# Involution: taps summed by accumulating DMAs, the middle tap made on GpSimd, four tap sets turned on TensorE

## The chip, the cores and the metric

The program runs on one Trainium2 chip, on all 8 cores at once. Each core computes one image of a batch of 8 and exchanges nothing with the others. The metric is the device time of the slowest core, in microseconds (us). The times of the kernel before are 796.89, 798.03 and 884.05 us, so the median is 798.03 us. The profile is of one execution that took 797.89 us.

Each core has TensorE (PE in the profile, with PEld for its weight loads), VectorE (DVE), ScalarE (ACT), GpSimd (POOL) and SyncE (SP), which issues DMAs. Each engine runs its own instruction list in order and waits on semaphores for the others.

## The reference, cut to what matters

An image is 256 channels of 128 x 128 pixels, in float32. Two layers follow each other, each with a residual and a group normalisation before it:

```python
x = x + involution(_gn(x))
x = x + linear_attention(_gn(x))

def involution(x):                      # 16 groups of 16 channels, 3 x 3 taps
    y = einsum('oc,bchw->bohw', w1, x) + b1          # 256 -> 64 channels
    y = depthwise_conv3x3(y, wd) + bd
    w = (einsum('oc,bchw->bohw', w2, y) + b2).reshape(B, 16, 3, 3, H, W)
    for kh in range(3):
        for kw in range(3):
            out += xp[:, :, :, kh:kh + H, kw:kw + W] * w[:, :, kh, kw][:, :, None]
    return out
```

The sum over the nine taps is what this case is about: each pixel has its own nine weights for each group, and every channel of a group uses them.

## The kernel before, in words

The involution works on blocks of four image rows, 32 blocks, and inside a block on two pairs of rows, 64 pairs in all (`PAIRS`). Pixels of a row lie on the 128 partitions, and the 256 channels lie along the free axis. A ring of eight turned rows (`ring`, in the tile `arena`) holds the normalised input; `prod` (in `arena` too) holds, for four rows, nine products of 256 channels.

For each pair q the stages are:

- TensorE makes the tap weights of the pair in a PSUM bank (`weights`: one bf16 matmul for the biases at L1239, then four float32 ones at L1249, which the trace shows as eight instructions).
- VectorE multiplies weights and input in four instructions (`products`): three taps (the row above), three taps (the row below), the middle tap alone at L929, and two taps (the sides). The three others are all at L906.
- GpSimd adds the three taps below to the three above (L429, 1536 elements a partition) and one side tap on top (L433, 512 elements).
- TensorE turns the results back to channels on partitions and sums them in PSUM, with shifts by one pixel in the turning matrix (`turned`, L1255). There are five tap sets of a pair: three sums (`gather`, 12 transposes) and two single products (`gather_last`, 8 transposes).
- ScalarE adds the mean and writes the result (`add_mean`, L559), and later sums squares of it for the next normalisation (`sum_x1`, L573).

For the next block TensorE meanwhile makes y (`y_of`, L1165; `y_rest`, L1186), the turned input (`fill`, L1205, two a block) and the depthwise convolution (`depthwise`, L1220). ScalarE copies these out of PSUM (`y_high_out` and `y_low_out`, L531; `xt_out`, L552; `y2_out`, L539) and normalises the rows three blocks ahead (`normalise`, L505).

The order on each engine is written out by hand, in a function `step(s, par)` of each engine that is run for the blocks s = -1 to 31. No scheduler moves anything. Semaphores of the stretch: `w_ready` (weights), `mult_two` and `mult_done` (VectorE), `sum_two` and `sum_done` (GpSimd), `last_used` and `inv_ready` (TensorE has read its operands), `xt_evac` (a pair of ring rows is there), `y_high` and `y_evac`, `x1_done` and `x1_summed` (ScalarE). After the involution a short stretch of small instructions makes the second normalisation, and then the attention stage runs.

Of the kernel before, what the change touches and what calls it, by code (L numbers as in the profile page):

```python
# [24 lines left out]
ALU = mybir.AluOpType  # L25
ACT = mybir.ActivationFunctionType

P = 128
# [13 lines left out]
MIDDLE = (TAPS - 1) * GROUPS  # L42
ROW_W = MIDDLE + 2 * GROUPS

W2_PARTS = ((0, KW), (2, KW), (1, KW - 1), (1, None))
W2_SIZES = [2 * GROUPS * (n or 2) for _, n in W2_PARTS]

# [36 lines left out]

BIAS_ROWS = 96
# [9 lines left out]
def two_block_kernel(nc, x, consts_in, b2, bv, inside_in, wk_in, bk, wq_in, wv_in, out, x_store, wq_store):  # L95
# [3 lines left out]
    with ExitStack() as ctx:  # L99
# [54 lines left out]
        b2_mid = sb("b2_mid", [1, 2, GROUPS])  # L154
        gn_std = sb("gn_std", [P, 2])
# [19 lines left out]
        sums = [place[:, :].rearrange("p (s k c) -> p s k c", s=2, k=KW), prod[:, 2:BR, 2 * KW:TAPS, :]]  # L175
# [93 lines left out]
        mult_two = sem("mult_two")  # L269
        mult_done = sem("mult_done")  # L270
        sum_two = sem("sum_two")
        sum_done = sem("sum_done")
        end_first = sem("end_first")
        end_middle = sem("end_middle")
# [50 lines left out]
        def row_pair(rows, first_row, second_row):  # L325

            step = second_row - first_row
            end = second_row + (1 if step > 0 else -1)
            return rows[:, first_row:end if end >= 0 else None:step, :]

# [87 lines left out]
        def _(pool):  # L418
            def involution():
                def add_products(s, pair):  # L420


                    rows, total = slice(2 * pair, 2 * pair + 2), sums[pair]

                    pool.wait_ge(mult_two, 2 * s + pair + 1)
                    if pair == 0 and s > 0:

                        pool.wait_ge(inv_ready, BR * (s - 1) + 2)
                    nc.gpsimd.tensor_tensor(total, prod[:, rows, 0:KW, :], prod[:, rows, 2 * KW:TAPS, :], ALU.add).then_inc(sum_two, 1)  # L429

                    pool.wait_ge(mult_done, 2 * s + pair + 1)
                    pool.wait_ge(sum_two, 2 * s + pair + 1)
                    nc.gpsimd.tensor_tensor(total[:, :, 0, :], total[:, :, 0, :], prod[:, rows, KW, :], ALU.add).then_inc(sum_done, 1)  # L433

                for q in range(PAIRS - 1):
                    add_products(q // 2, q % 2)
# [54 lines left out]
        def _(act):  # L491
# [49 lines left out]

            def xt_out(b, par, f):

                if 2 * b - 2 + f > 0:

                    act.wait_ge(mult_done, 2 * b - 2 + f)
                if b == 0 and f == 0:
# [6 lines left out]
            def add_mean(s, pair):  # L554

                q = 2 * s + pair
                act.wait_ge(inv_ready, 2 * q + 2)
# [981 lines left out]
```

## Time and profile before

| | |
|---|---|
| median of the runs | 798.03 us |
| profiled execution, its time and its span | 797.89 us, 795.9 us |
| loads and first normalisation, until VectorE's first product | 0 to 83.6 us |
| involution, first product to last | 83.6 to 417.2 us |
| second normalisation and attention | the rest |
| busy in 120 to 400 us: PE, DVE, POOL, ACT | 280.0, 276.0, 254.5, 196.9 us |

Starts and durations are in us from the first instruction. VectorE's, ScalarE's and GpSimd's instructions overlap a little with the next (the next starts before the last one's end is written), so what an instruction takes of its engine is the distance from its start to the next start; its own duration counts where another engine waits for its result. The chain of waits gives TensorE's time in that way already.

### The profile page before, as it was taken

Reading aid. Unit: us, or ns where it says so; the run is one execution under the profiler, and the core shown is the slowest. Engines: PE = TensorE matmul, PEld = TensorE weight load, DVE = VectorE, ACT = ScalarE, POOL = GpSimd, SP = SyncE. Lnnn points to the kernel's source line nnn. Section 1 sums busy time; section 2 is a strip of 40 time slices with the busy share of each in tenths; the row PEclk is TensorE's granted clock in tenths of the full one; section 3 lists DMA queues with packets and bytes.
Section 4 is the critical chain, followed back from the end, with each engine's and each line's share of the span. In section 5 each row is a group of like instructions: output and inputs, shape, how many; then the busy total and the mean of one; then the engine's idle time right before and its main releaser. Section 6 shows DMA issues by size and latency. Waiting matters only on the chain.

```text
span 795.9 us, 15366 instructions; the slowest of 8 cores (791.9 to 795.9 us)
## 1 busy us (share of the span) xinstructions
PE 710.9 (89%) x5758; PEld 589.2 (74%) x5758; DVE 669.1 (84%) x927; ACT 547.4 (69%) x1129; POOL 465.6 (58%) x272
## 2 busy tenths in 40 slices
PE   1006899999999999999996999999999999999997
PEld 0003799999999999999984777777777677777775
DVE  4776799999999999999997999999998455555555
ACT  0001477776666667777654877788888899999994
POOL 0500599999999999999972443334442354445543
PEclk9999999999999999999999999999999999999999
DMA  8990000000000000000005788888889366555663
GB/s 248 323 326 26 2 1 2 2 1 2 1 2 1 1 2 1 1 2 1 2 1 124 172 182 182 190 182 173 187 182 207 111 207 211 190 194 200 212 201 117
DMA packets 109680, 86.97 MB, mean 109 GB/s; under 512 B 70692, under 2 KB 87976, under 8 KB 109608
## 3 DMA queue, kind: packets, MB, share of 16 engines
q1 hardware_dynamic: 109608, 86.01, 39.5%
q8 instruction: 46, 0.75, 0.4%
q14 instruction: 26, 0.21, 0.1%
HBM read 35.39 MB, written 33.82 MB: 87 GB/s over the span
## 4 chain that ended last, share of the span: by engine, by line
PE 64%; DVE 21%; issue 5%; SPq 4%; DMA 3%; ACT 1%; DVEq 1%; POOLq 0%; POOL 0%; ACTq 0%
PE ps L1255 17%; PE ps L1379 10%; PE ps L1220 8%; PE ps L1428 7%; PE ps L1249 6%; DVE arena L1005 5%; DVE ps L1012 5%; DVE arena L984 5%; PE ps L1165 4%; SPq L350 4%; PE ps L1205 3%; DMA X<-x_in 3%; PE ps L1440 3%; DVE arena L996 3%; DVE arena L906 2%
## 5 line engine op out<-in xcount | busy, mean ns | idle before, releaser
L906 DVE TENSOR_TENSOR arena<-ps,arena 128x1536 f32<-128x1536 f32 (+1 forms) x192 | 296.0, 1573 | 10.8 <-PE ps L1249 6.1
L429 POOL TENSOR_TENSOR place<-arena 128x1536 f32<-128x1536 f32 x32 | 110.9, 3466 | 59.8 <-DVE arena L906 59.8
L442 POOL TENSOR_TENSOR arena<-arena 128x512 f16<-128x512 f32 x64 | 74.3, 1161 | 118.3 <-DVE arena L996 118.3
L452 POOL TENSOR_TENSOR arena<-arena 128x512 f32<-128x512 f32 x64 | 81.2, 1269 | 98.7 <-ACT arena L686 98.7
L1255 PE MATMUL ps<-consts,arena 128*128 128x128 f32 x912 | 115.7, 275 | 1.2 <-DVE arena L906 1.2
L429 POOL TENSOR_TENSOR arena<-arena 128x1536 f32<-128x1536 f32 x31 | 107.9, 3479 | 9.5 <-DVE arena L906 9.4
L1255 PEld LDWEIGHTS ps<-consts,arena 128*128 128x128 f32 x912 | 100.9, 141 | 14.0 <-issue 12.8
L1359 PE MATMUL ps<-arena 128*128 128x258 f16 x768 | 96.0, 274 | 7.0 <-DVE arena L1018 1.2
L1348 PE MATMUL ps<-wk_parts,arena 128*128 128x256 f16 x768 | 95.4, 275 | 4.7 <-POOL arena L442 4.7
L1359 PEld LDWEIGHTS ps<-arena 128*128 128x128 f16 x768 | 69.0, 96 | 33.7 <-DVE arena L1018 23.0
L1379 PE MATMUL ps<-arena,place 128*128 128x512 f16 x384 | 88.4, 379 | 0.0
L1348 PEld LDWEIGHTS ps<-wk_parts,arena 128*128 128x128 f16 x768 | 75.3, 98 | 15.7 <-POOL arena L442 5.9
L1090 DVE TENSOR_TENSOR X<-ps,X 128x1024 f32<-128x1024 f32 x31 | 38.0, 1225 | 53.0 <-PE ps L1440 53.0
L1220 PE MATMUL ps<-y,wdiag 128*128 128x256 f16 x576 | 68.5, 273 | 1.1 <-ACT y L531 0.9
L638 ACT ACTIVATE arena<-arena 128x512 f32<-128x512 f32 x64 | 40.3, 630 | 37.4 <-DVE arena L1005 37.4
L1379 PEld LDWEIGHTS ps<-arena,place 128*128 128x128 f16 x384 | 37.5, 98 | 37.9
L1249 PEld LDWEIGHTS ps<-consts,y 128*128 128x128 f32 x512 | 64.0, 192 | 0.7
L552 ACT COPY arena<-ps 128x512 f32<-128x512 f32 x64 | 36.8, 577 | 39.8 <-PE ps L1205 39.8
L559 ACT ACTIVATE X<-ps,gn_mean 128x256 f32<-128x256 f32 x126 | 58.2, 468 | 8.7 <-PE ps L1255 8.7
L1249 PE MATMUL ps<-consts,y 128*128 128x96 f32 (+1 forms) x512 | 64.1, 268 | 0.0
L1428 PE MATMUL ps<-arena 128*128 128x132 f32 x512 | 63.0, 276 | 0.1
L1220 PEld LDWEIGHTS ps<-y,wdiag 128*128 128x128 f16 x576 | 56.2, 98 | 8.0 <-ACT y L531 1.5
(160 smaller groups left out, 1363.7 us busy)
## 6 DMA issues: line engine op xcount, KB each, us to landing
x_store<-arena SPq DMA_DIRECT2D x64, 256.0 KB, 2.5
arena<-x_store SPq DMA_DIRECT2D x64, 256.0 KB, 3.1
out_dram<-X SPq DMA_DIRECT2D x31, 512.0 KB, 3.0
X<-x_in SPq DMA_DIRECT2D x13, 1024.0 KB, 25.6
X<-x_in SPq DMA_DIRECT2D x6, 512.0 KB, 16.1
arena<-arena SPq DMA_TRANSPOSE x64, 3.1
consts<-consts_in SPq DMA_DIRECT2D x1, 616.0 KB
out_dram<-X SPq DMA_DIRECT2D x2, 256.0 KB, 2.1
```

What stands on the lines that cost most here:

```text
L429: nc.gpsimd.tensor_tensor(total, prod[:, rows, 0:KW, :], prod[:, rows, 2 * KW:TAPS, :], ALU.add).then_inc(sum_two, 1)
L442: nc.gpsimd.tensor_tensor(x_parts[:, u % X_SLOTS, 1, :, :, :].rearrange("p t h m -> p (t h m)"), xs[:, u % 2, :, :, :].rearrange("p t h m ...
L452: nc.gpsimd.tensor_tensor(q_sb[:, par, h, :], q_sb[:, par, h, :], q_act[:, par, h, :], ALU.add).then_inc(q_ready, 1)
L559: ins = nc.scalar.activation(X[:, h, bass.ds(q * 2 * COLS, 2 * COLS)], ps[:, INV_BANK + pair, h * 2 * COLS:(h + 1) * 2 * COLS], ACT.Identi ...
L906: return nc.vector.tensor_tensor(prod[:, r:r + 2, tap:tap + taps, :].rearrange("p r k (g c) -> p r k g c", c=GC), weight[:, :, weights_at: ...
L1220: ins = mm(ps[:, Y2_BANK, 0:2 * COLS].rearrange("p (r c) -> p r c", r=2), wdiag[:, tap_part, e, kw, :], y_slots(y_part, 2 * b + e)[:, :, k ...
L1249: ins = mm(into, y2[:, par, pair, KW - 1 - kw:KW - 1 - kw + COLS], columns, start=False, stop=(n is None))
L1255: return mm(ps[:, INV_BANK + r // 2, o:o + P], source, turns[:, KERNEL_COLS[k % KW], :], start=start, stop=stop, is_transpose=True)
L1348: ins = mm(z, x_parts[:, u % X_SLOTS, xp, t, h, :], wk_parts[:, wp, h, :], start=(h == 0 and xp == 0 and wp == 0), stop=(h == 1 and xp == 1))
L1359: ins = mm(ps[:, KX_BANK + h, 0:HALVES * XT_READ].rearrange("p (i m) -> p i m", i=HALVES), k_parts[:, par, kp, t, h * P:(h + 1) * P], xt_p ...
L1379: ins = mm(z, wq_parts[:, wp, ih, h * P:(h + 1) * P], q_parts[par][xp][:, :, ih, :], start=(xp == 0 and wp == 0 and ih == 0), stop=(xp == ...
L1428: ins = mm(ps[:, NUM_BANK + c, h * NUM_COLS:(h + 1) * NUM_COLS], q_sb[:, par, h, c * P:(c + 1) * P], kv_w[:, h, :], start=True, stop=True)
```

## The change

Per pair of rows, the work is dealt out anew:

- ScalarE copies the weights of the middle tap from PSUM to a small SBUF tile `w_mid` (`middle_out`, 64 elements a partition), and signals `mid_copied`.
- GpSimd multiplies the middle tap from it (`multiply_middle`), adds the two side taps to two of the three taps above (`add_products`), and then issues a DMA that adds the three taps below to the three above, in SBUF (`accum_op=ALU.add`). Such a DMA is issued from GpSimd's queue. The sums lie in three buffers in turn (`SUM_BUFS`), each with a semaphore `sum_landed`.
- VectorE makes eight taps in four instructions: two side taps, two taps above, one tap above, three taps below. The taps above are written straight into the buffer of sums.
- TensorE turns four tap sets: the middle product (`gather_direct`, 4 transposes) and three sums (`gather_sum`, 12). The weights lie in another order, and take three float32 matmuls where there were four.
- The orders of TensorE's and ScalarE's `step` change, and the last two pairs are turned by a new function `last_step` without DMAs.

The heart of the diff:

```diff
-W2_PARTS = ((0, KW), (2, KW), (1, KW - 1), (1, None))
+W2_PARTS = ((0, KW), (2, KW), (1, TAP_ROWS))
...
-        sums = [place[:, :].rearrange("p (s k c) -> p s k c", s=2, k=KW), prod[:, 2:BR, 2 * KW:TAPS, :]]
+        sums = [prod[:, 2:BR, 0:KW, :], place[:, :].rearrange("p (s k c) -> p s k c", s=2, k=KW), prod[:, 0:2, 0:KW, :]]
...
+                def multiply_middle(q):
+                    pool.wait_ge(mid_copied, q + 1)
+                    pool.wait_ge(xt_evac, q + 1)
+                    if q >= 2:
+                        pool.wait_ge(last_used, q - 1)
+                    here, r = q % 4 * 2, q % 2 * 2
+                    nc.gpsimd.tensor_tensor(halves_first(prod[:, r:r + 2, 2 * KW - 1, :]),
+                                            w_mid[:, q % 2, :, :, :].unsqueeze(4).to_broadcast([P, 2, 2, GROUPS, GC // 2]),
+                                            halves_first(ring[:, here:here + 2, :]), ALU.mult).then_inc(mid_done, 1)
+                def add_products(q):
+                    r, total = q % 2 * 2, sums[q % SUM_BUFS]
+                    pool.wait_ge(mult_side, q + 1)
+                    nc.gpsimd.tensor_tensor(total[:, :, 0:2, :], total[:, :, 0:2, :], prod[:, r:r + 2, KW:2 * KW - 1, :], ALU.add).then_inc(add_done, 1)
+                    pool.wait_ge(mult_done, q + 1)
+                    pool.wait_ge(add_done, q + 1)
+                    nc.gpsimd.dma_start(total.rearrange("p r k c -> p r (k c)"), prod[:, r:r + 2, 2 * KW:TAPS, :].rearrange("p r k c -> p r (k c)"),
+                                        accum_op=ALU.add).then_inc(sum_landed[q % SUM_BUFS], 16)
...
+            def middle_out(q):
+                act.wait_ge(w_ready, q + 1)
+                if q >= 2:
+                    act.wait_ge(mid_done, q - 1)
+                nc.scalar.copy(w_mid[:, q % 2, :, :, :], middle_weights(q % 2)).then_inc(mid_copied, 1)
...
+                    def sides():
+                        if q >= 2:
+                            dve.wait_ge(add_done, q - 1)
+                        return multiply(prod[:, r:r + 2, KW:2 * KW - 1, :], KW - 1, 2, here)
+                    def wait_total():
+                        if q >= SUM_BUFS:
+                            dve.wait_ge(inv_ready, 2 * (q - 2))
+                    def below():
+                        if q >= 2:
+                            dve.wait_ge(sum_landed[(q - 2) % SUM_BUFS], 16 * ((q - 2) // SUM_BUFS + 1))
...
+                            dve.wait_ge(xt_evac, q + 2)
+                        return multiply(prod[:, r:r + 2, 2 * KW:TAPS, :], KW, 1, here + 1)
...
+                    sides()
+                    wait_total()
+                    multiply(total[:, :, 0:2, :], 2, 0, above).then_inc(mult_side, 1)
+                    multiply(total[:, :, 2:KW, :], 1, 0, above, first=2)
+                    below().then_inc(mult_done, 1)
...
+                def gather_sum(q):
+                    pe.wait_ge(sum_landed[q % SUM_BUFS], 16 * (q // SUM_BUFS + 1))
+                    turn_rows(INV_BANK + q % 2, sums[q % SUM_BUFS], (0, 1, 2), stop=True).then_inc(inv_ready, 2)
```

TensorE's list, one block of the middle of the involution, before (`arena`/`place` hold products and sums; L1255 turns, L1239 and L1249 make weights, L1165 and L1186 make y, L1205 fills, L1220 is the depthwise convolution):

```order
L1165 MATMUL ps<-xn,consts 64x256 [waits y_evac,xn_ready]
L1255 MATMUL ps<-consts,arena 128x128 [waits mult_done]
L1186 MATMUL ps<-y,neg_ident 128x256 [waits y_high]
L1255 MATMUL ps<-consts,arena 128x128 [waits sum_done]
L1205 MATMUL ps<-consts,xn 128x128 [waits xt_evac]
L1220 MATMUL ps<-y,wdiag 128x256 [waits y2_evac,y_evac]
L1255 MATMUL ps<-consts,arena 128x128 [waits mult_done,x1_done]
L1239 MATMUL ps<-b_parts,inside_bf 128x320 [waits mult_done,y2_evac]
L1249 MATMUL ps<-consts,y 128x2x3x16 x2
L1255 MATMUL ps<-consts,place 128x128 [waits sum_done]
L1239 MATMUL ps<-b_parts,inside_bf 128x320 [waits mult_done]
```

And now (L1333 turns, L1317 and L1324 make weights, L1242 and L1263 make y, L1282 fills, L1297 is the depthwise convolution):

```order
L1242 MATMUL ps<-xn,consts 64x256 [waits y_evac,xn_ready]
L1282 MATMUL ps<-consts,xn 128x128 [waits xt_evac]
L1333 MATMUL ps<-consts,arena 128x128 [waits mid_done]
L1263 MATMUL ps<-y,neg_ident 128x256 [waits y_high]
L1333 MATMUL ps<-consts,arena 128x128 [waits sum_landed0]
L1297 MATMUL ps<-y,wdiag 128x256 [waits y2_evac,y_evac]
L1333 MATMUL ps<-consts,arena 128x128 [waits mid_done,x1_done]
L1317 MATMUL ps<-b_parts,inside_bf 128x384 [waits mid_copied,mult_done,y2_evac]
```

The rows show the first instruction of each step of the block: the first fill has moved ahead of the first turning, the turnings wait for other semaphores, and the weights of a pair wait for `mid_copied` as well.

ScalarE's list, one block, before (L531 is y's two halves, L552 the ring copy, L559 the mean, L539 y2, L505 the normalisation, L573 the squares):

```order
L531 ACTIVATE y<-ps,consts 128x2x128 [waits y2_mm,y_mm]
L531 ACTIVATE y<-ps,consts 128x2x128 [waits y_less]
L552 COPY arena<-ps 128x512 [waits xt_mm,mult_done]
L559 ACTIVATE X,stats<-ps,gn_mean 128x256 [waits inv_ready]
L539 ACTIVATE y<-ps,consts,w_scale 128x2x128 [waits y2_mm]
L505 ACTIVATE xn<-X,gn_shift,gn_rstd 128x512 [waits xt_mm]
L552 COPY arena<-ps 128x512 [waits xt_mm,mult_done]
L573 ACTIVATE unread,stats<-X,gn_neg 128x512 [waits x1_done]
L559 ACTIVATE X,stats<-ps,gn_mean 128x256 [waits inv_ready]
```

And now (L582 copies the middle tap's weights, L565 is y's halves, L595 the ring copy, L607 the mean, L573 y2, L539 the normalisation, L622 the squares):

```order
L582 COPY w_mid<-ps 128x64 [waits mid_done,w_ready]
L565 ACTIVATE y<-ps,consts 128x2x128 [waits y2_mm,y_mm]
L595 COPY arena<-ps 128x512 [waits xt_mm,mid_done,mult_done]
L565 ACTIVATE y<-ps,consts 128x2x128 [waits y_less]
L607 ACTIVATE X,stats<-ps,gn_mean 128x256 [waits inv_ready]
L573 ACTIVATE y<-ps,consts,w_scale 128x2x128 [waits y2_mm]
L595 COPY arena<-ps 128x512 [waits xt_mm,mid_done,mult_done]
L582 COPY w_mid<-ps 128x64 [waits mid_done,w_ready]
L539 ACTIVATE xn<-X,gn_shift,gn_rstd 128x512 [waits xt_mm]
L607 ACTIVATE X,stats<-ps,gn_mean 128x256 [waits inv_ready]
L622 ACTIVATE unread,stats<-X,gn_neg 128x512 [waits x1_done]
```

Each row is the first of its step (the mean, the normalisation and the squares are two instructions each). The normalisation, a mean and the squares now stand one behind the other between the copy of the first pair's middle weights and that of the second pair's, and y's first half comes after them.

GpSimd's list now, one pair:

```order
L448 TENSOR_TENSOR arena<-w_mid,arena 128x2x2x128 [waits last_used,xt_evac,mid_copied]
L458 TENSOR_TENSOR arena<-arena 128x2x512 [waits mult_side]
L463 DMA arena<-arena 128x2x768 [waits add_done,mult_done]
```

Two adds of 1536 and 512 elements stood there before; now a multiplication of 512, an add of 1024 and the DMA.

## Rows read from the trace of the kernel before

**Rows 1.** The page's first line: the profiled execution's span.
```profile
span 795.9 us, 15366 instructions; the slowest of 8 cores (791.9 to 795.9 us)
```

**Rows 2.** Busy time by engine, 120 to 400 us: the stretch, its length, each engine's busy.
```profile
120.00:400.00 280.00, 280.00 (x2493) 257.27 (x2492) 276.00 (x216) 196.88 (x512) 254.47 (x109) 1.00 0.01 1
```

**Rows 3.** The chain of waits, 230 to 242 us: start, us, engine, tile, line, count.
```profile
231.05 1.01 PE ps L1165 x8
232.06 1.02 PE ps L1255 x8
233.09 0.11 PE ps L1186
233.20 1.31 PE ps L1255 x12
234.51 0.44 PE ps L1205 x4
234.95 1.98 PE ps L1220 x18
...
237.36 0.87 PE ps L1255 x8
238.23 0.14 PE ps L1239
238.37 0.84 PE ps L1249 x8
...
241.50 0.57 PE ps L1165 x3
```

**Rows 4.** The timeline of VectorE, 84 to 110 us: start, us, line, instruction, count, [idle].
```profile
83.60 3.42 DVE L906 TENSOR_TENSOR arena<-ps,arena 128x1536 f32<-128x1536 f32 x2 [6.15 <-PE ps L1249]
86.94 0.68 DVE L929 TENSOR_TENSOR arena<-ps,arena 128x512 f32<-128x512 f32 x1
87.54 4.54 DVE L906 TENSOR_TENSOR arena<-ps,arena 128x1024 f32<-128x1024 f32 x3
92.00 0.68 DVE L929 TENSOR_TENSOR arena<-ps,arena 128x512 f32<-128x512 f32 x1
```

**Rows 5.** The timeline of GpSimd, 235 to 250 us.
```profile
241.12 1.28 POOL L433 TENSOR_TENSOR arena<-arena 128x512 f32<-128x512 f32 x1
242.75 3.47 POOL L429 TENSOR_TENSOR place<-arena 128x1536 f32<-128x1536 f32 x1 [0.36 <-DVE arena L906]
```

**Rows 6.** The timeline of ScalarE, 235 to 258 us.
```profile
237.43 1.51 ACT L505 ACTIVATE xn<-X,gn_shift,gn_rstd 128x512 f32<-128x512 f32 x2
238.84 0.57 ACT L552 COPY arena<-ps 128x512 f32<-128x512 f32 x1
239.31 0.72 ACT L573 ACTIVATE unread<-X,gn_neg 128x512 bf16<-128x512 f32 x1
...
240.91 0.45 ACT L559 ACTIVATE X<-ps,gn_mean 128x256 f32<-128x256 f32 x1
...
241.72 0.20 ACT L559 ACTIVATION_READ_ACCUMULATOR X<-ps,gn_mean 128x1 f32 x1
242.56 0.48 ACT L531 ACTIVATE y<-ps,consts 128x256 f16<-128x256 f32 x1 [0.65 <-PE ps L1165]
```

**Rows 7.** Groups of instructions by line and form, 120 to 400 us: busy, mean ns.
```profile
L532 ACT ACTIVATE y<-ps,consts 128x128 f16<-128x128 f32 x1 | 0.4, 370 | 1.0 <-PE ps L1165 1.0
```

**Rows 8.** The page's DMA issues (KB each, us to landing), and its GB/s in 40 slices.
```profile
GB/s 248 323 326 26 2 1 2 2 1 2 1 2 1 1 2 1 1 2 1 2 1 124 172 182 182 190 182 173 187 182 207 111 207 211 190 194 200 212 201 117
...
x_store<-arena SPq DMA_DIRECT2D x64, 256.0 KB, 2.5
...
out_dram<-X SPq DMA_DIRECT2D x31, 512.0 KB, 3.0
```

**Rows 9.** The timeline 396 to 428 us: a DMA issue, and VectorE's wait for ScalarE's last squares.
```profile
419.39 0.22 DVE L958 TENSOR_REDUCE x_before<-stats 128x2 f32<-128x64 f32 x1 [1.07 <-ACT unread L573]
419.60 0.37 SPq L379 DMA_DIRECT2D place<-wv_in  x1
```

More of the change, by code:

```diff
@@ L419, in involution @@
             def involution():
[L420 to L436, printed above, removed]
+                def multiply_middle(q):
[15 more added lines that the diff above has]
+                                        accum_op=ALU.add).then_inc(sum_landed[q % SUM_BUFS], 16)
+                for q in range(PAIRS - 2):
+                    multiply_middle(q)
+                    add_products(q)
+                multiply_middle(PAIRS - 2)
+                multiply_middle(PAIRS - 1)
             def attention():
@@ L590, in step @@
                 def step(s, par):
+                    if s == 0:
+                        middle_out(0)
+                    if s >= 0:
+                        middle_out(2 * s + 1)
                     if ahead(s, 1):
                         y_high_out(s + 1)
+                    if ahead(s, 1) and s >= 0:
+                        xt_out(s + 1, 1 - par, 0)
+                    if ahead(s, 1):
                         y_low_out(s + 1)
@@ L924, in products @@
-                    if s > 0 and pair == 1:
-                        dve.wait_ge(inv_ready, row - 2)
-                    multiply(2 * KW, KW, KW * GROUPS, here + 1).then_inc(mult_two, 1)
-                    middle = nc.vector.tensor_tensor(
-                        prod[:, r:r + 2, 2 * KW - 1, :].rearrange("p r (g c) -> p r g c", c=GC // 2),
-                        weight[:, :, MIDDLE:ROW_W].unsqueeze(3).to_broadcast([P, 2, 2 * GROUPS, GC // 2]),
-                        ring_rows(here).rearrange("p r (g c) -> p r g c", c=GC // 2), ALU.mult)
@@ L1233, in weights @@
                         pe.wait_ge(mult_done, 2 * s + pair - 1)
+                        pe.wait_ge(mid_copied, 2 * s + pair - 1)
                     if s == 0 and pair == 0:
                         pe.wait_ge(std_ready, 1)
[L1237 to L1239 removed]
+                    both = tap_weights(pair)
@@ new lines, in step, with last_step @@
+                    fill(s + 1, 1 - par, 1)
+                    gather_direct(2 * s)
+                    weights(s + 1, 1 - par, 0)
+                    if before:
+                        gather_sum(2 * s - 1)
+                def last_step(q):
+                    gather_middle(q, END_BANKS[0])
+                    gather_side(q)
+                    gather_sum(q - 2)
+                    gather_first(q)
+                    gather_below(q).then_inc(end_gathered, 1)
+                    gather_first(q + 1, start=True)
+                    gather_sum(q - 1)
+                    gather_middle(q + 1, END_BANKS[1])
+                    gather_side(q + 1)
+                    gather_below(q + 1).then_inc(inv_ready, 4)
```

235 lines of the change are left out of this document (120 added, 115 removed).

## The prediction

> **What bounds the kernel now.** I read the busy time of the steady stretch first, then the chain of waits in it, then the timelines of the engines that the change touches. From 120 to 400 us TensorE is busy all of the time and VectorE 276.0 of 280 us [rows 2]; GpSimd has 25 us left and ScalarE 83 us. Two engines look full, and the chain of waits says which one sets the pace: it never leaves TensorE, and a block (two pairs of rows) takes 241.50 - 231.05 = 10.45 us [rows 3]. The pieces of a block add up to that: y 1.01, eight transposes 1.02, y's rest 0.11, twelve transposes 1.31, fill 0.44, depthwise 1.98, fill 0.44, eight transposes 0.87, weights 0.14 + 0.84, twelve transposes 1.31, weights 0.98 [rows 3] (the second fill and the second twelve are like the first). VectorE comes close behind. Its pitches, start to start, are (86.94 - 83.60)/2 = 1.67 us for 1536 elements, 0.60 for 512, and 92.00 - 87.54 - 2 x 1.67 = 1.12 for 1024 [rows 4], so a pair takes 5.06 and a block 10.12 us. The reader is to see that taking work from TensorE alone gains at most 0.33 us a block, and that the change takes it from both.
>
> **What each engine needs for a block after the change.**
>
> - *TensorE.* Five tap sets become four: 8 transposes less, at 0.87/8 = 0.109 us. One float32 matmul less for each pair is two instructions, at 0.84/8 = 0.105 us, four in a block. 10.45 - 0.87 - 0.42 = 9.16 us.
> - *VectorE.* 1.67 + 2 x 1.12 + 0.60 = 4.51 us a pair, 9.02 a block.
> - *GpSimd.* 512 elements take 1.28 us and 1536 take 3.47 [rows 5], hence 2.14 ns an element, and 2.37 us for the add of 1024. The multiplication of 512 I put at 1.28, as it has two inputs too. With 0.05 us for the wait on its own add this is 3.70 us a pair, and the DMA's issue comes on top, call it D. D stands in GpSimd's order, between one pair's add and the next pair's multiplication, so it is paid in full. A block is 7.40 + 2D.
> - *The accumulating DMA.* It moves 128 x 1536 x 4 bytes = 786 KB a pair, in a stretch in which the DMA engines are nearly idle (1 or 2 GB/s, rows 8).
> - *ScalarE.* Two small copies more. A 128-element ACTIVATE takes 0.37 us [rows 7], a 256-element one 0.48 [rows 6], so 64 elements take about 0.31, of which 0.09 overlaps with the next instruction: 0.22 of the engine, 0.44 a block, where 83 us in 280 were free. Its busy share hides it. Its order doesn't, as follows.
>
> **The loop that I expect to set the pace.** In the new order ScalarE does, behind the weights of a block's first pair: copy of the middle weights 0.22, normalisation 1.41 (237.43 to 238.84), mean 1.06 (240.91 to 241.92, and 0.05 because the next instruction waits for its result), squares 1.60 (239.31 to 240.91), copy of the middle weights 0.22, and y's first half 0.48 [rows 6]. Signals add about 0.05 each at both ends: y ended at 241.50 + 1.01 = 242.51 on TensorE and ScalarE began at 242.56 [rows 3, 6]. Together 5.10 us. Only then can TensorE go on at y's rest: 0.11, twelve transposes 1.31, depthwise 1.98, fill 0.44, four transposes 0.44, and the next weights, 0.14 + 6 x 0.105 = 0.77, whose results are seen some 0.1 us after the last is issued: 5.15 us. Then the loop is closed. It takes 10.25 us. In the kernel before, y's two halves stood ahead of everything and the normalisation, the squares and two means were spread over the block, and ScalarE waited for TensorE there; now TensorE waits for ScalarE, about 1.1 us a block, in front of y's rest. The gain of 1.3 us on TensorE shrinks to 10.45 - 10.25 = 0.20 us.
>
> **The unknown prices.** No DMA is issued by GpSimd in this trace. From below, D is the 0.37 us of a DMA issue on SP's queue [rows 9]. From above: the DMA has 256 contiguous runs of 3 KB to read and to write; if GpSimd spent on each of 1024 items (four a run) what it spends on an element, D were 2.37 us, and with 512 items (a read and a write) it were 1.28 us [rows 5]. I take 1.28, since one item for each read and each write is what the DMA needs at least. GpSimd then needs 9.96 us a block, below 10.25, and this is the term with the least room: it holds up to D = (10.25 - 7.40)/2 = 1.42. The Trainium skill ("GPSIMD Engine Reference", section 4) says that a pair of GpSimd's own cores writes the descriptors of such a DMA; no row here shows it.
>
> For the transfer, 256 KB land in 2.5 us and 512 KB in 3.0 [rows 8], so 2.0 us plus 0.5 for each 256 KB: 3.5 us for 768 KB if the add costs nothing. If reading the target as well doubles the part that grows, 5.0 us. If two reads and one write share the 326 GB/s of the loads [rows 8], 7.2 + 2.0 = 9.2 us. I take 5.0 and, with D, 6.3 us from the end of a pair's products to landing. VectorE needs the landing for the three taps below two pairs on, that is 2 x 5.12 - 1.67 = 8.6 us later, and TensorE turns the sum 7 to 8 us later; so it is hidden, and cover is 2.3 us. The Trainium skill ("Collectives: The Full Stack", the bandwidth ceiling in part 3) has an add in the DMA at half the rate of a copy, since it needs two reads, 31 GB/s an engine for a copy; an estimate by it is 3.2 us for 16 engines and 786 KB, plus the fixed part, which would leave the pace as it is. No row here shows it.
>
> **The sum.** 31 blocks x 0.20 = -6.2 us. The last block has no such loop behind it and goes at VectorE's pace, -1.1. The first product waits for the copy of the middle weights, +0.4. After the last product twelve transposes remain instead of eight, +0.4. And ScalarE's last squares wait for the mean of the last but one pair, with squares of a whole block still to do behind it; VectorE already waited 1.07 us for them [rows 9], and I put this at +1.5. Total -5.0 us, attention unchanged. The profiled execution took 797.89 us, with a span of 795.9 [rows 1]; 797.9 - 5.0 = **792.9 us**, and the median of the runs was 0.1 us above the profiled one: 793 us. Of this kernel, 2% is about what a measurement can tell from no change; -0.6% is within.
>
> **Rivals.**
>
> - *The issue on GpSimd takes over (slower).* The place is GpSimd's queue, the price 2 x 31 = 62 us for each us of D above 1.42. D = 1.7 gives 793 + 17 = 810 us; D = 2.37 gives 793 + 59 = 852. Over 2% slower (814 us) begins at D = 1.76. For it: 9.96 of 10.25 us is already a tight sum, and a multiplication with a repeated operand may cost more than an add. Against: the low bound is far off. Chance 0.27, of which 0.20 lies beyond 814 us.
> - *The landing is late.* VectorE then sits in front of the three taps below. Beyond 8.6 us each us costs 1 us a block, 31 us in all; 10 us give 793 + 43 = 836 us. If a transfer occupies the DMA engines for 7.2 us, a block takes 14.4 us and the kernel some 920. For it: the upper bound lies there. Against: the middle value has 2.3 us of cover. Chance 0.10, nearly all beyond 814.
> - *The loop over ScalarE doesn't close* (the squares or the mean leave room that I don't see), and D is below 1.0. Then TensorE's 9.16 us, with some 0.15 where the array changes its width behind y (1.02 against 0.87 us for eight transposes, rows 3), give 31 x 1.15 = 36 us less: about 760 us. With D = 1.28, GpSimd's 9.96 give 783. For it: VectorE and TensorE both get the room. Against: the durations of the loop are all in the trace. Chance 0.10.
> - *My forecast*, with both covers holding: 0.53, its own range 788 to 798.
>
> **The numbers.** Predicted 793 us. Faster by over 2% (below 782): the third rival, 0.10. Slower by over 2%: 0.20 + 0.09 = 0.29. Within 2%: the rest, 0.61. The range leaves out the 760s (0.09) and the far ends of D and of the landing (about 0.10): 786 to 838 us.
>
> **What the profile after would show.** The chain of waits crosses between TensorE and ScalarE, with the block at 10.2 to 10.3 us and TensorE idle about 1.1 us a block at y's rest, released by ScalarE. VectorE idles about 1.2 us a block. GpSimd is nearly full and waits little for the first two taps above. If GpSimd is full without a gap, its order sets the pace and D is (block - 7.4)/2. If VectorE's idle time stands in front of the three taps below, released by a DMA, the landing is late. TensorE busy throughout with a block near 9.3 us would prove the loop wrong.

## The result: slower, and the profile after

The changed kernel takes 804.4 us (median of four runs, 803.53 to 804.7). The kernel before, run between them, takes 798.89 us. The ratio is 1.0067, with a 95% interval of 1.0048 to 1.0087: slower by 0.7%, little but more than the interval allows for noise, where I forecast 793 us, a little faster. Single executions can fall in a slower state, with some cores at a lower granted clock (884.05 us once for the kernel before), and the ratios leave these out. The profiled execution took 804.7 us with a span of 802.9, against 795.9 in [rows 1].

The page of the changed kernel, with its chain by engine and its new DMA queue (packets, MB, share of 16 engines; then KB each and us from issue to landing):

```profile
span 802.9 us, 14924 instructions; the slowest of 8 cores (797.4 to 802.9 us)
...
q0 software_dynamic: 16864, 48.76, 34.2%
...
POOL 36%; PE 25%; DVE 20%; issue 10%; SPq 4%; DMA 3%; ACT 2%; POOLq 1%; DVEq 1%; ACTq 0%
...
arena<-arena POOLq DMA_DIRECT2D x41, 768.0 KB, 6.6
...
place<-arena POOLq DMA_DIRECT2D x21, 768.0 KB, 6.4
```

GpSimd leads the chain, in which it had a share of 0% before. Busy time from 120 to 400 us, in the columns of [rows 2] (PE, PEld, DVE, ACT, POOL, clock, DMA share, GB/s):

```profile
120.00:400.00 280.00, 261.34 (x2178) 223.04 (x2177) 248.11 (x217) 205.92 (x568) 249.89 (x162) 1.00 0.85 152
```

TensorE fell from 280.0 to 261.3 us and VectorE from 276.0 to 248.1. The work left both, as planned, and neither bounds the kernel now. The DMA engines, nearly idle in [rows 8], are busy 85% of the time. The chain of waits (start, us, what), which was all TensorE in [rows 3]:

```profile
234.67 1.18 POOL place L463
235.85 1.11 POOL arena L448
236.96 2.35 POOL arena L458
239.31 0.03 issue
239.33 0.02 POOLq L462
239.35 0.49 issue
239.84 0.04 POOLq L446
239.88 1.18 POOL arena L463
```

From 230 to 252 us it never leaves GpSimd: DMA 1.18, multiplication 1.11, add 2.33 to 2.35, and then 0.56 to 0.58 us between the end of the add and the DMA that waits for it. That is 239.88 - 234.67 = 5.21 us a pair. Over the whole involution, the 2nd to the 62nd DMA start at 94.10 and 407.37 us, 313.3/60 = 5.22 us a pair. Before, it was 10.45/2 = 5.22 [rows 3]. So one bound was exchanged for another of the same height.

The waits in the same stretch (who, for whom: us in total, times, longest):

```profile
DVE arena L956 <- DMA arena<-arena: 22.5, 25, 2.5
POOL arena L463 <- POOL arena L458: 20.3, 36, 0.9
PEld ps L1263 <- ACT y L565: 15.0, 26, 0.9
POOL place L463 <- POOL place L458: 9.7, 17, 0.9
DVE arena L956 <- DMA place<-arena: 9.0, 17, 1.0
```

Three candidates stand side by side: GpSimd waiting for its own add (30.0 us), VectorE waiting for the landing (31.5 us), and TensorE waiting for ScalarE at y's rest (15.0 us, the loop of my forecast). A table of waits can't say which of them sets the pace.

**Where the 7.0 us of span went.** Slowest core against slowest core:

| stretch | before | after | difference |
|---|---|---|---|
| start to VectorE's first product | 83.60 | 83.33 | -0.3 |
| first product to the end of the last | 333.6 | 336.45 | +2.9 |
| last product to the reduction behind the last squares | 2.21 | 5.16 | +2.95 |
| the rest, attention for the most part | 376.5 | 378.0 | +1.5 |

The pace cost nothing and gained nothing; the end of the involution costs nearly six microseconds on this core. The other cores lost less: from the first product to the end of the last it is 333.6 us on every core before, and 335.0 to 336.6 us on the eight cores after; from there to the reduction it is 4.75 to 5.16 us. Here it is, VectorE first (start, us, line, instruction, count, idle before):

```profile
408.63 1.76 DVE L956 TENSOR_TENSOR arena<-ps,arena 128x1536 f32<-128x1536 f32 x1 [1.60 <-DMA arena<-arena]
415.23 4.55 DVE L956 TENSOR_TENSOR arena<-ps,arena 128x1536 f32<-128x1536 f32 x3 [4.84 <-PE ps L1333]
...
424.94 0.22 DVE L1035 TENSOR_REDUCE x_before<-stats 128x2 f32<-128x64 f32 x1 [2.80 <-ACT unread L622]
```

TensorE:

```profile
405.47 0.66 PE L1333 MATMUL ps<-consts,arena 128*128 128x128 f32 x4 [0.17 <-ACT X L607]
409.74 9.72 PE L1333 MATMUL ps<-consts,arena 128*128 128x128 f32 x60 [3.60 <-POOL arena L448]
```

And TensorE's granted clock (first of the last three numbers) in the same place, by stretches of 2 us:

```profile
408.00:410.00 2.00, 0.26 (x1) 0.27 (x2) 1.37 (x1) 0.00 (x0) 2.00 (x3) 0.75 0.53 94
410.00:412.00 2.00, 2.00 (x11) 2.00 (x11) 0.39 (x1) 0.00 (x0) 0.71 (x1) 0.50 1.04 186
412.00:414.00 2.00, 2.00 (x11) 2.00 (x10) 0.00 (x0) 0.00 (x0) 0.00 (x0) 0.50 0.66 117
414.00:416.00 2.00, 2.00 (x12) 2.00 (x11) 0.77 (x1) 0.84 (x4) 0.00 (x0) 0.54 0.00 0
416.00:418.00 2.00, 2.00 (x21) 2.00 (x20) 2.00 (x2) 0.48 (x3) 0.00 (x0) 1.00 0.00 0
```

`last_step` begins with the middle product of pair 62, which GpSimd makes late, because the DMA of pair 61 stands ahead of it. TensorE sits idle for 3.60 us, and then the granted clock is 0.50 to 0.54 (1.2 of 2.4 GHz) from 410 to 416 us; about eleven matmuls start in each 2 us there, against 21 from 416 to 418. In the kernel before it was 1.00 in each of these stretches. The last three products of VectorE wait 4.84 us for those slow transposes. Behind them ScalarE is late with its last squares by 2.80 us, against 1.07 in [rows 9].

### The profile page after: what moved, and what is told of

Its sections match the earlier page's. It is cut to its first block, busy times and chain, and to the rows that moved or that the text cites. A ratio compares the mean times of both kernels' runs of the same rounds, so it can differ in the third digit from the quotient of the medians.

```text
span 802.9 us, 14924 instructions; the slowest of 8 cores (797.4 to 802.9 us)
## 1 busy us (share of the span) xinstructions
PE 695.8 (87%) x5398; PEld 555.4 (69%) x5398; DVE 635.4 (79%) x925; ACT 557.5 (69%) x1193; POOL 456.3 (57%) x334
## 4 chain that ended last, share of the span: by engine, by line
POOL 36%; PE 25%; DVE 20%; issue 10%; SPq 4%; DMA 3%; ACT 2%; POOLq 1%; DVEq 1%; ACTq 0%
POOL arena L458 12%; PE ps L1464 10%; POOL arena L448 9%; PE ps L1513 7%; POOL place L458 6%; POOL arena L463 6%; DVE arena L1082 5%; DVE ps L1089 5%; DVE arena L1061 4%; SPq L370 4%; PE ps L1525 3%; DMA X<-x_in 3%; POOL place L463 3%; DVE arena L1073 3%; PE ps L1333 1%
## 5 line engine op out<-in xcount | busy, mean ns | idle before, releaser
L956 DVE TENSOR_TENSOR arena<-ps,arena 128x1024 f32<-128x1024 f32 (+2 forms) x212 | 258.6, 1279 | 48.1 <-DMA arena<-arena 26.2
L448 POOL TENSOR_TENSOR arena<-w_mid,arena 128x512 f32<-128x512 f32 x64 | 97.5, 1532 | 47.5 <-ACT w_mid L582 47.5
L1333 PE MATMUL ps<-consts,arena 128*128 128x128 f32 x812 | 109.6, 279 | 9.8 <-DMA arena<-arena 5.8
L458 POOL TENSOR_TENSOR arena<-arena 128x1024 f32<-128x1024 f32 x41 | 115.0, 2806 | 1.3 <-DVE arena L956 1.3
L1333 PEld LDWEIGHTS ps<-consts,arena 128*128 128x128 f32 x812 | 94.0, 144 | 13.2 <-DMA arena<-arena 8.7
L607 ACT ACTIVATE X<-ps,gn_mean 128x256 f32<-128x256 f32 x126 | 58.3, 467 | 45.6 <-PE ps L1333 45.5
L1297 PE MATMUL ps<-y,wdiag 128*128 128x256 f16 x576 | 68.5, 273 | 1.7 <-ACT y L565 1.7
L463 POOL DMA_DIRECT2D arena<-arena x41 | 49.5, 1206 | 24.3 <-POOL arena L458 22.6
L1297 PEld LDWEIGHTS ps<-y,wdiag 128*128 128x128 f16 x576 | 56.1, 98 | 8.7 <-ACT y L565 2.1
L1513 PEld LDWEIGHTS ps<-arena 128*128 128x128 f32 x512 | 60.1, 190 | 0.5 <-POOL arena L486 0.4
L458 POOL TENSOR_TENSOR place<-place,arena 128x1024 f32<-128x1024 f32 x21 | 59.2, 2820 | 0.0
```

Of the source, the lines that this page charges most:

```text
L448: nc.gpsimd.tensor_tensor(halves_first(prod[:, r:r + 2, 2 * KW - 1, :]), w_mid[:, q % 2, :, :, :].unsqueeze(4).to_broadcast([P, 2, 2, GROU ...
L458: nc.gpsimd.tensor_tensor(total[:, :, 0:2, :], total[:, :, 0:2, :], prod[:, r:r + 2, KW:2 * KW - 1, :], ALU.add).then_inc(add_done, 1)
L463: nc.gpsimd.dma_start(total.rearrange("p r k c -> p r (k c)"), prod[:, r:r + 2, 2 * KW:TAPS, :].rearrange("p r k c -> p r (k c)"), accum_o ...
L956: return nc.vector.tensor_tensor(into.rearrange("p r k (g c) -> p r k g c", c=GC), tap_weights(pair)[:, h, :, first * GROUPS:(first + taps ...
L1297: ins = mm(ps[:, Y2_BANK, 0:2 * COLS].rearrange("p (r c) -> p r c", r=2), wdiag[:, tap_part, e, kw, :], y_slots(y_part, 2 * b + e)[:, :, k ...
L1333: ins = mm(ps[:, bank, o:o + P], source[:, r, k - taps[0], h * P:(h + 1) * P], turns[:, KERNEL_COLS[k % KW], :], start=(start and (r, h, k ...
```

## The experiments

The theories. **A**: GpSimd's own queue sets the pace, with ScalarE's loop right behind it. **B**: the landing of the DMA does. **C**: ScalarE's loop does, as forecast. All edits are against the changed kernel, and all ratios against the kernel before.

**1. The squares out of ScalarE's loop.**

```diff
                     if ahead(s, 1):
                         y_low_out(s + 1)
+                    if s > 1:
+                        sum_x1(s - 2)
...
                         add_mean(s - 1, 1)
+                    if s == NB - 1:
                         sum_x1(s - 1)
```

> ScalarE's squares of a block are moved behind y's second half of the next step, so that they no longer stand between the mean and y's first half. Theory A (GpSimd's own order, 5.19 us a pair, sets the pace): the loop over ScalarE was not closed, the steady pair stays at 5.19 us and the time at 804 us (802 to 806). Theory B (the landing of the accumulating DMA sets it: VectorE waits 31.5 us for landings from 120 to 400 us): the same, no change. Theory C (my forecast's loop over ScalarE, TensorE waits 23 us for y's first half there): the loop loses 1.6 us of 10.25 a block, so the time falls by up to 25 us, to 780.

Measured: 806.18 us, ratio 1.009 (1.0066 to 1.0114). This takes out the loop that C calls the limit, and nothing is gained. GpSimd's DMA still waits 20.2 + 9.7 us for the add, VectorE still 20.6 + 9.7 us for landings. C is refuted as the limit of this kernel.

**2. One add less on GpSimd.**

```diff
-  nc.gpsimd.tensor_tensor(total[:, :, 0:2, :], total[:, :, 0:2, :], prod[:, r:r + 2, KW:2 * KW - 1, :], ALU.add)
+  nc.gpsimd.tensor_tensor(total[:, :, 0, :], total[:, :, 0, :], prod[:, r:r + 2, KW, :], ALU.add)
```

> GpSimd adds one side tap instead of two (512 elements for 1024), so one tap of nine is left out of the sum; everything else stays. It takes 1.05 us a pair from GpSimd. Theory A with the loop over ScalarE right behind (10.0 to 10.25 us a block with the copy at its measured 0.1 us): the steady pair goes from 5.19 to 5.0 or 5.1 us, the time from 804 to about 793 to 799 us, and TensorE's wait for y's first half grows. Theory B: GpSimd is early anyway, the pair stays at 5.19, 804 us. Theory C: 804 us too.

Measured: 790.9 us, ratio 0.9897 (0.9876 to 0.9919). The DMA is as before: 1.20 us of issue, 768 KB. The waits say what happened:

```profile
POOL arena L463 <- DVE arena L956: 43.7, 36, 1.5
...
PEld ps L1263 <- ACT y L565: 23.7, 26, 0.9
```

GpSimd now waits for VectorE, VectorE hardly waits for a DMA any more (0.2 us, once), and TensorE waits in each block for y's first half from ScalarE. Its chain holds one block of TensorE, from y's rest at 230.93 to the next at 241.06: 10.13 us. That is close to the loop that I had forecast at 10.25; run 5 shows its parts.

**3. Both edits together.**

> Both edits together (one side tap left out of the sum). Theory A with the loop over ScalarE as the next bound: now neither is in the way and a block takes 9.1 to 9.4 us (TensorE's 9.16, VectorE's 9.02), the time falls by 30 to 38 us to 766 to 774 us; the sum of the two single effects would be much less. Theory B: the DMA still takes its time, at most 5 us less. Theory C: the same as the reordering alone.

Measured: 769.47 us, ratio 0.9625 (0.9607 to 0.9643). The one edit alone gained nothing, the other 13.5 us, both 35 us: two limits of nearly the same height lie one behind the other. From 120 to 400 us TensorE is busy 273.04 and VectorE 264.19 us:

```profile
120.00:400.00 280.00, 273.04 (x2327) 242.65 (x2325) 264.19 (x260) 216.37 (x605) 197.29 (x167) 0.99 0.89 160
```

**4. A smaller DMA**: it adds two taps below, 512 KB instead of 768.

```diff
-  nc.gpsimd.dma_start(total.rearrange(...), prod[:, r:r + 2, 2 * KW:TAPS, :].rearrange(...),
+  nc.gpsimd.dma_start(total[:, :, 0:2, :].rearrange(...), prod[:, r:r + 2, 2 * KW:TAPS - 1, :].rearrange(...),
```

> The DMA adds two taps instead of three (512 KB for 768 KB in as many runs), so one tap is left out of the sum; GpSimd, VectorE and TensorE do what they did. Theory B: landings come some 1.4 us earlier, VectorE's wait for them (31.5 us in 280) goes and the time falls by 20 us or more. Theory A: VectorE waits elsewhere and the time stays at 802 to 804 us, only landing and DMA share fall (from 6.6 us and 0.85 to about 5.2 and 0.57); the issue stays at 1.20 us if it goes by the number of runs, and falls to about 0.8 if it goes by bytes.

Measured: 805.3 us, ratio 1.0077 (1.0052 to 1.0103). The landing is 5.0 us instead of 6.6, the share of the DMA engines 0.59 instead of 0.85, and the time is the same. The issue takes the same 1202 ns. And VectorE still waits for landings nearly as long as before, 21.7 + 7.4 us for 22.5 + 9.0:

```profile
DVE arena L956 <- DMA arena<-arena: 21.7, 24, 2.2
```

B is refuted for this kernel. A landing 1.6 us shorter would have removed most of a wait of at most 2.5 us if that wait set the pace; instead nearly all of it is still there, and the time did not move: GpSimd starts the DMA at its own pace, and VectorE's wait is a symptom of that.

**5. The same work on GpSimd, in another order**: the middle product of the next pair between the add and the DMA that waits for it.

```diff
                     nc.gpsimd.tensor_tensor(... ALU.add).then_inc(add_done, 1)
+                    multiply_middle(q + 1)
                     pool.wait_ge(mult_done, q + 1)
                     pool.wait_ge(add_done, q + 1)
...
+                multiply_middle(0)
                 for q in range(PAIRS - 2):
-                    multiply_middle(q)
                     add_products(q)
-                multiply_middle(PAIRS - 2)
                 multiply_middle(PAIRS - 1)
```

> GpSimd's multiplication of the next pair's middle tap is put between the add and the DMA that waits for it, so that the 0.56 us of hand-over from the add to the DMA's issue is filled. Theory A (GpSimd's queue sets the pace, 1.18 + 1.11 + 2.33 + 0.56 us a pair): the queue needs 4.65 us a pair, ScalarE's loop becomes the bound at 10.0 to 10.1 us a block, and the time falls as with one add less, from 804 to about 791 to 796 us. Theory B (landing): the issue comes up to 1.1 us later behind the products, so landings come later and the time stays or rises. If the 0.56 us is no wait but GpSimd's own work for a DMA, it stays wherever the DMA stands, and the time is 804 us.

Measured: 791.91 us, ratio 0.9915 (0.9898 to 0.9932). GpSimd's timeline (last column: idle before the instruction):

```profile
237.49 2.36 POOL L457 TENSOR_TENSOR arena<-arena 128x1024 f32<-128x1024 f32 x1 [0.18 <-DVE arena L954]
239.82 1.07 POOL L448 TENSOR_TENSOR arena<-w_mid,arena 128x512 f32<-128x512 f32 x1
240.84 1.18 POOL L462 DMA_DIRECT2D arena<-arena  x1
242.54 2.36 POOL L457 TENSOR_TENSOR place<-place,arena 128x1024 f32<-128x1024 f32 x1 [0.53 <-DVE place L954]
```

The 0.56 us of hand-over is gone: the multiplication covers it. GpSimd needs 2.33 + 1.02 + 1.17 = 4.52 us a pair and now waits for others. The chain of the same kernel crosses between TensorE and ScalarE:

```profile
239.06 0.10 ACT w_mid L580
239.16 0.39 ACT y L563
239.55 0.05 issue
239.60 0.28 PE ps L1261
...
249.18 0.10 ACT w_mid L580
```

A block is 249.18 - 239.06 = 10.12 us. This chain follows TensorE for some 9 us of the block (left out above) and shows only the end of ScalarE's part. Whether the loop is the one of my forecast is seen in ScalarE's timeline, at its copy of the weights of a block's first pair:

```profile
234.79 0.21 ACT L580 COPY w_mid<-ps 128x64 f32<-128x64 f32 x1 [0.61 <-PE ps L1322]
...
244.91 0.21 ACT L580 COPY w_mid<-ps 128x64 f32<-128x64 f32 x1 [0.61 <-PE ps L1322]
```

ScalarE waits 0.61 us for TensorE's weights, then works without a gap from 234.79 until y's first half is there, and TensorE, idle for 0.66 us, goes on at 239.60: 4.81 us. From there TensorE needs 5.31 us until the next weights are copied at 244.91. Each waits for the other at the place that I had named.

This is A shown from the side: only the order on GpSimd changed, and the kernel takes 12 us less. The edit also makes the middle product earlier, but TensorE did not wait for it in the changed kernel from 120 to 400 us, so that can't be the gain.

**6. The end alone.** `last_step` takes the middle product of pair 62 last but one instead of first.

```diff
-                    gather_middle(q, END_BANKS[0])
-                    gather_side(q)
+                    gather_side(q, start=True)
                     gather_sum(q - 2)
                     gather_first(q)
+                    gather_middle(q, END_BANKS[0], first=False)
```

> Only the last step of TensorE's list is changed: the side taps of pair 62, the sum of pair 60 and the first taps of pair 62 are turned ahead of the middle tap of pair 62. In the profile of the changed kernel TensorE sat 3.6 us for that middle tap, ran the next 24 transposes at half clock (5.4 us for 2.6), and VectorE waited 4.8 us for the sum of pair 60 to be turned. If this is where the end was lost, VectorE's wait of 4.8 us goes, and the time falls by 3 to 5 us, from 804 to 799 to 801 us. If the end is set by the last landings, less than 1 us.

Measured: 802.71 us, ratio 1.0042 (1.0025 to 1.0059), 2.0 us less than the changed kernel by the ratios, give or take 2.1, where I had expected 3 to 5. VectorE's wait of 4.84 us is gone, but TensorE's idle time only shrank: it now waits 2.41 us for the landing of pair 60, and its granted clock is 0.64 from 412 to 416 us.

```profile
410.11 7.56 PE L1333 MATMUL ps<-consts,arena 128*128 128x128 f32 x52 [2.41 <-DMA arena<-arena]
```

**7. Edits 1, 5 and 6 together.**

> All three edits: late issue, squares out of the way of y's first half, and the end. Theory A, with TensorE at 9.16 to 9.3 us a block as the next bound: 30 to 38 us less than 804, about 766 to 774 us, faster than both kernels with every tap computed. If landings bound it (4.4 us a DMA, share 0.85 of the DMA engines), a block can't go below 8.9 us, and the later issue may hold VectorE up at the taps below: then 775 to 790 us.

Measured: 779.95 us, ratio 0.9767 (0.9749 to 0.9784), faster than both kernels, though short of the 766 to 774 that I hoped for. Its waits from 120 to 400 us:

```profile
DVE arena L957 <- DMA arena<-arena: 13.2, 19, 2.0
POOL arena L457 <- DVE arena L957: 9.7, 19, 0.9
...
PEld ps L1334 <- DMA arena<-arena: 6.9, 10, 1.4
```

The DMAs start from 89.0 to 382.7 us: 293.7/61 = 4.81 us a pair. Its chain goes through landings of 6.96 us and VectorE's products. With GpSimd in time, theory B has its turn; run 10 tests that.

**8. The same DMA as a copy, without the add.**

```diff
-  ..., accum_op=ALU.add).then_inc(sum_landed[q % SUM_BUFS], 16)
+  ...).then_inc(sum_landed[q % SUM_BUFS], 16)
```

> The DMA copies instead of adding, so the three taps above and the two side taps are overwritten by the taps below and left out of the sum. If the read of the target doubles the growing part of a landing, the landing falls from 6.6 us to about 4.4 and the DMA share from 0.85 to 0.45; if the add is free, both stay. Theory A: the time stays at 802 to 806 us, since GpSimd's queue is unchanged.

Measured: 791.56 us (one run). I had expected no gain, since I took the queue as unchanged; the issue explains it. The issues of this kernel (ns least, median, most; first and last start):

```profile
L463 POOL DMA_DIRECT2D arena<-arena x41: 745/745/912, 91.1 to 394.0; - x41
```

An issue of 1202 ns is 745 ns for a copy, so GpSimd's pair is 0.46 us shorter and ScalarE's loop binds. The landing falls from 6.6 to 3.9 us, and the DMA engines' share from 0.85 to 0.40 at the same 768 KB. The wait behind the add stays at 0.56 us. The add thus costs twice: on the DMA engines, which doesn't matter here, and on GpSimd, which does.

**9. Half the runs**: the DMA adds one row instead of two.

```diff
-  nc.gpsimd.dma_start(total.rearrange(...), prod[:, r:r + 2, 2 * KW:TAPS, :].rearrange(...),
+  nc.gpsimd.dma_start(total[:, 0, :, :].rearrange(...), prod[:, r, 2 * KW:TAPS, :].rearrange(...),
```

> The DMA of a pair adds only one of the pair's two rows (128 runs of 3 KB, 384 KB); the other row's taps below are left out of the sum. It asks what the 1.20 us of the issue on GpSimd goes by, and whether GpSimd's queue is what binds. If the issue goes by the number of runs, it is 0.6 to 0.75 us here (two taps of 512 KB in 256 runs had taken the same 1.20). If it is a fixed price of an adding DMA, it stays at 1.20. The landing should be 4 to 5 us and the share of the DMA engines near 0.43, half of 0.85. Time, if GpSimd's queue was the limit of the changed kernel: its pair falls by some 0.5 us to 4.7, and ScalarE's order, found at 5.0 to 5.05 us a pair, binds next: 790 to 793 us, as for the copying DMA. If the time stays at 802 to 806, GpSimd's queue was not the limit.

Measured: 789.98 us (one run), landing 4.0 us, share 0.43.

```profile
L463 POOL DMA_DIRECT2D arena<-arena x41: 876/876/1042, 86.5 to 389.7; - x41
```

The issue takes 876 ns for 128 runs, above the 0.6 to 0.75 that I expected, and 1202 ns for 256 runs of either 2 or 3 KB (runs 4 and 5). Two points give some 2.5 ns a run on top of 0.55 us, if it is a line. The time is the one that A expects once the issue is 0.33 us cheaper.

**10. The fast version with the smaller DMA** (edits of 7 and of 4).

> The fast version with all three edits, but its DMA adds two taps below instead of three (512 KB instead of 768); one tap is left out of the sum. In the changed kernel this same cut gained nothing (805.3 us). If the landing has become the limit of the fast version (its chain runs through DMA landings of 6.96 us, with 4.81 us a pair, and DMA engines at a share of 0.89), a landing of about 5.0 us takes it away, and GpSimd's queue binds next at 1.08 + 2.36 + 1.20 = 4.64 us a pair, or TensorE: 61 x 0.17 = 10 us less, 768 to 773 us. If the fast version is still bound by an engine's own order, the time stays at 778 to 781 us.

Measured: 766.35 us, ratio 0.9603 (0.9587 to 0.9619), 1.7% below run 7. The same cut gained nothing in the changed kernel. The first and last DMA start at 88.0 and 372.5 us, so a pair takes 284.5/61 = 4.66 us, with landings of 5.0 to 5.1 us. From 120 to 380 us:

```profile
120.00:380.00 260.00, 259.69 (x2264) 234.35 (x2263) 254.91 (x222) 210.04 (x586) 250.24 (x166) 1.00 0.65 113
```

TensorE is busy 259.69 of 260 us, and VectorE's waits for landings are down to 0.6 us. So the landing was the limit of run 7, 0.15 us a pair above TensorE's own work, and TensorE is the limit behind it: from 230 to 242 us the chain of waits holds nothing else. GpSimd's queue has as little room: it waits some 2 us for others in the 260.

**11. Without the edit of the end** (edits 1 and 5 alone).

> The fast version without the edit of the last step: middle product of the next pair between add and issue, squares of a block moved behind y's second half, last step as in the changed kernel. In the slow kernel the edit of the end gained 1.7 to 2 us. If the ends are independent of the pace, this is 781.5 to 782.5 us. If the middle product of pair 62 comes early here anyway (it is now multiplied ahead of the issue of pair 61), TensorE does not wait for it at the end, and the edit of the end is worth nothing: 779.5 to 780.5 us.

Measured: 778.45 us, ratio 0.9756 (0.9741 to 0.977), the same as run 7 by the intervals. The middle product of pair 62 comes ahead of the last DMA here anyway. TensorE's idle time at this place is 0.88 us, and it stays at its full clock of 1.00:

```profile
389.98 5.46 PE L1334 MATMUL ps<-consts,arena 128*128 128x128 f32 x48 [0.88 <-DMA arena<-arena]
```

This is the version to keep: two moved steps, 2.4% faster than the kernel before and 3.1% faster than the change as it was made.

**12. Work for TensorE's idle time at the end**, in the changed kernel.

```diff
                 def last_step(q):
+                    pe.wait_ge(xt_evac, PAIRS)
+                    keep_busy(XT_BANK, 4)
                     gather_middle(q, END_BANKS[0])
```

> The changed kernel with four matmuls of 384 columns (some 0.8 us each) into an idle PSUM bank, ahead of TensorE's wait for the middle product of pair 62, where it sat idle for 3.60 us and afterwards ran at a granted clock of 0.50 for the next 24 transposes (5.4 us instead of 2.6). Nothing else changes. If the idle stretch lowers the clock and the clock is what the end pays for, the granted clock stays at 1.00 from 405 to 420, VectorE's wait of 4.84 us falls to about 2, and the kernel gains 2.5 to 3 us: 801.5 to 802 us. If the filling makes the real work late by as much, or the clock falls for another reason, the time stays at 804 to 805.

Measured: 801.33 us, ratio 1.0044 (1.0031 to 1.0057), 1.8 us less than the changed kernel by the ratios, give or take 1.9. TensorE's timeline:

```profile
405.98 2.75 PE L1190 MATMUL ps<-consts 128*128 128x384 f32 x8
409.84 6.77 PE L1333 MATMUL ps<-consts,arena 128*128 128x128 f32 x60 [1.11 <-POOL arena L448]
```

And two stretches of its busy times and clock:

```profile
410.00:412.00 2.00, 2.00 (x20) 2.00 (x20) 0.50 (x1) 0.00 (x0) 0.81 (x1) 1.00 1.09 194
412.00:414.00 2.00, 2.00 (x21) 2.00 (x19) 1.22 (x1) 1.29 (x5) 0.00 (x0) 1.00 0.69 123
```

The useful transposes start at 409.84 as against 409.74 and are the same 60, but they take 6.77 us instead of 9.72, at a clock of 1.00. VectorE's wait for them is 2.28 us instead of 4.84, and its reduction behind the last squares stands at 422.11 instead of 424.94. Nothing but matmuls with an unused result was added. So the idle time itself cost little; the half clock after it cost 2.8 us on the slowest core. All eight cores say the same: the granted clock is 1.00 from 406 to 418 us on each, and from the first product to the end of the last they take 333.6 to 333.9 us, as against 335.0 to 336.6 in the changed kernel and 333.6 before. The mean gain of a core is 1.9 us, which fits the 1.8 of the ratios. The 2.80 us that VectorE waits for ScalarE's last squares stay.

## Why the prediction was wrong, step by step

- **What each engine needs.** TensorE's 9.16 us a block, plus the 0.15 that I had set beside it, is 9.31; run 10, where TensorE is full, took 2 x 4.66 = 9.33. VectorE, 9.02 by forecast, was busy 254.91 us of 260 there, 9.15 a block. Both steps held.
- **GpSimd, the step that failed.** I had 1.28 for the multiplication, 2.37 for the add, 1.28 for D and 0.05 for the wait on its own add, 4.98 us a pair. Measured: 1.11, 2.33, 1.18 and 0.56, together 5.18. Three terms were a little high, among them the one that I had called unknown. The one that I had not doubted, the hand-over from an add to a DMA that waits for it, is eleven times what I took. I had read 0.05 us off hand-overs between TensorE and ScalarE [rows 3, 6] and applied it to a DMA issue behind an instruction of its own queue. Twice 5.18 is 10.36, above the 10.25 of the loop. My limit was for D alone, 1.42; with the hand-over at 0.56 it would have been 0.9. D itself came out near its value by luck: I had charged 512 items for a read and a write of each run, but a copying DMA with just these takes 0.75 us (run 8), and the adding one 1.20.
- **The loop over ScalarE.** It exists, and closes in 10.12 us (runs 2, 5 and 9) where I had 10.25. ScalarE's part is 4.81 us for my 5.10, since the copies of the middle weights take 0.10 of ScalarE and not 0.22; TensorE's is 5.31 for 5.15. With GpSimd relieved the kernel goes at this pace and takes 790 to 792 us. The forecast of 793 us was that of run 5, not of this kernel.
- **The landing.** 6.4 to 6.6 us from issue, where I had D and 5.0 = 6.3 in all. But I had counted these from the end of a pair's products, and the DMA starts later, behind GpSimd's add. In the changed kernel's timeline (the taps below, then the DMA of the same pair):

```profile
241.09 2.89 DVE L956 TENSOR_TENSOR arena<-ps,arena 128x1536 f32<-128x1536 f32 x2 [0.54 <-DMA place<-arena]
...
245.03 1.20 POOL L463 DMA_DIRECT2D arena<-arena  x1 [0.56 <-POOL arena L458]
```

The taps below take 1.76 us of the 2.89, so the DMA starts 2.2 us after the products (1.5 for the pair that starts at 231.40), and from products to landing it is 8.0 to 8.7 us. Of the room of 8.6 us next to nothing is left: VectorE waits 31.5 us for landings, though that does not set the pace (run 4). At 4.81 us a pair the room is 2 x 4.81 - 1.67 = 7.95 us. In run 7 the DMA of 233.10 starts some 1.2 us after its products and takes 6.96, 8.2 in all, and the landing binds (run 10).
- **The steady sum.** -6.2 us was expected and about zero came: 5.22 us a pair before and after.
- **The end, the second step that failed.** I had -1.1, +0.4 and +1.5 there, and +0.4 at the first product. The first product came 0.3 us earlier, which says nothing of the change: it comes anywhere from 80.3 to 83.7 us on the cores of either kernel. The end cost +2.9 up to the last product and +2.95 from there. I had counted the instructions behind the last product, and not who waits for whom ahead of it: a queue that begins with the latest of its operands, and a clock at half behind the idle time (run 12). The squares were in the sum, at +1.5; VectorE's wait for them went from 1.07 to 2.80 us, +1.7. By the table, the end is most of the 7.0 us: without it a kernel at the same pace would be slower only by what the attention took.
- **The attention** was costed at nothing; it took 1.5 us more on the slowest core, 378.0 us. On the eight cores the rest after the reduction is 375.6 to 378.0 us, as against 375.4 to 376.8 before. TensorE's granted clock on the slowest core was 0.50 from 428 to 436 us, but core 2 took 378.0 us too with 0.79 and 1.00 there, so this stretch alone does not explain it. The cause stays open.
- **The rivals.** The nearest was the one that ended on the other side: GpSimd's queue did take over, at its place. But its mechanism was a D above 1.42 us, and D was 1.20. The range of 786 to 838 us held the time; the sign was missed.

On the transfer itself: by the Trainium skill ("Collectives: The Full Stack", part 3) the add of a collective, made in the DMA from two reads, goes at half the rate of a copy. Run 8 agrees for this add in SBUF, with a share of 0.40 for the copy and 0.85 for the add of the same bytes. My estimate of 3.2 us from the rate in the Trainium skill was too low all the same: 0.85 of 5.22 us is 4.4 us of the 16 engines for each add, and 0.40 of 5.04 us is 2.0 for each copy.

## What to carry to other kernels

When two engines are full and a change takes work from both, add up every other engine's list with the same care, hand-overs included: GpSimd's was 0.2 us a pair too short on paper, and that was the whole gain. A DMA issue that waits for the instruction just ahead of it in its own queue should have other work placed between the two. Work out the last step of a pipeline on its own, by the order in which its operands become ready.

## What the runs showed of the hardware

- A DMA issued by GpSimd starts 0.56 us after the end of the GpSimd add that it waits for (30.0 us in 36 + 17 waits from 120 to 400 us). With a multiplication of 1.07 us between, nothing of that is left.
- Its issue takes 1202 ns for an adding DMA of 256 runs, whether of 2 or 3 KB, 876 ns for one of 128 runs of 3 KB, and 745 ns for a copying one of 256 runs. It goes by runs and by kind, not by bytes.
- Issue to landing of 768 KB from SBUF to SBUF: 6.4 to 6.6 us with the add, 3.8 to 3.9 without; 5.0 for 512 KB and 4.0 for 384 KB with the add.
- TensorE, idle for 3.60 us, came back at a granted clock of 0.50; with idle time cut to 1.11 us by matmuls of no use it stayed at 1.00, and 60 transposes took 6.77 us instead of 9.72. On the eight cores this was worth 1.9 us in the mean.
